# The node tables of three graph layers, written in groups of four and three blocks instead of pairs

**Trace summary.** One profiled execution on the slowest core, in us unless ns is written; L12 is line 12 of the kernel. 1 busy time (PEld: TensorE's weight loads), 2 busy tenths in 40 slices (PEclk: granted clock), 3 DMA queues, 4 the chain that ended last, 5 costly groups with the idle time before them and its releaser, 6 DMA issues. The chain is left out here.

```text
span 13310.7 us, 290803 instructions
## 1 busy us (share of the span) xinstructions
PE 9935.7 (75%) x54305; PEld 6371.3 (48%) x54306; DVE 9002.8 (68%) x35800; ACT 4339.4 (33%) x15653; POOL 8536.2 (64%) x8833
## 2 busy tenths in 40 slices
PE   4645555558888898688888855777777588888887
PEld 4423333334444444444444424555555366666666
DVE  5566666666666666666666666777777677777777
ACT  0000000014444444333333312333333156666653
POOL 0067777766777777377777734777777177777750
PEclk9955555559999999799999976888988588888889
DMA  0133333322233233122222211222223234444430
GB/s 22 39 94 80 80 80 80 80 78 81 78 78 78 78 78 76 39 52 52 52 52 52 52 37 41 54 54 54 54 54 52 43 102 108 108 108 107 108 78 19
DMA packets 622431, 903.90 MB, mean 68 GB/s; under 512 B 309405, under 2 KB 448957, under 8 KB 622132
## 3 DMA queue, kind: packets, MB, share of 16 engines
q0 software_dynamic: 367040, 816.32, 24.5%
q1 hardware_dynamic: 255348, 87.11, 2.6%
HBM read 845.50 MB, written 59.83 MB: 68 GB/s over the span
## 5 line engine op out<-in xcount | busy, mean ns | idle before, releaser
L1397 DVE TENSOR_TENSOR sums<-sums,bank 128x128 f32 (+3 forms) x8800 | 2768.0, 315 | 2737.1 <-PE bank L1275 2505.4
L1184 POOL DMA_INDIRECT conv_got<-rows_conv,conv_record x3520 | 3398.2, 965 | 1285.7 <-issue 949.6
L1275 PE MATMUL bank<-conv_got,conv_hot 128*128 128x128 bf16 (+1 forms) x10560 | 1452.2, 261 | 995.2 <-issue 545.7
L1184 POOL DMA_INDIRECT cos_got<-rows_cos,cos_record x1760 | 1666.3, 947 | 813.6 <-issue 498.2
L1184 POOL DMA_INDIRECT msg_got<-rows_msg,msg_record x1760 | 1733.2, 985 | 672.4 <-issue 527.2
L1184 POOL DMA_INDIRECT gat_got<-rows_gat,gat_record x1760 | 1676.2, 952 | 543.0 <-issue 425.4
L1275 PEld LDWEIGHTS bank<-conv_got,conv_hot 128*128 128x128 bf16 x10560 | 770.5, 110 | 1823.3 <-issue 875.6
L1275 PE MATMUL bank<-gat_got,gat_hot 128*128 128x260 f32 x3520 | 1355.4, 472 | 37.5 <-DVE gat_got L1386 6.7
L1248 PE MATMUL bank<-sums,cos_hotT 128*128 x3520 | 948.6, 356 | 385.1 <-ACT cos_hotT L1438 268.6
L1275 PE MATMUL bank<-msg_got,msg_hot 128*128 128x128 f32 x3520 | 850.8, 324 | 303.5 <-DMA msg_got<-rows_msg,msg_record 223.7
L1460 ACT ACTIVATE gat_got<-gat_got 128x64 f32<-128x64 f32 x3520 | 1024.6, 341 | 0.0
(11 more groups left out here) (351 smaller groups left out, 20511.5 us busy)
## 6 DMA issues: line engine op xcount, KB each, us to landing
conv_got<-rows_conv,conv_record POOLq DMA_INDIRECT x3520
msg_got<-rows_msg,msg_record POOLq DMA_INDIRECT x1760
cos_got<-rows_cos,cos_record POOLq DMA_INDIRECT x1760
gat_got<-rows_gat,gat_record POOLq DMA_INDIRECT x1760
rows_gat<-gat_rows_rows SPq DMA_DIRECT2D x98, 130.0 KB, 2.0
rows_conv<-first_part SPq DMA_DIRECT2D x14, 672.0 KB, 4.4
conv_record<-records_dst SPq DMA_DIRECT2D x440, 16.0 KB
rows_cos<-cos_rows_rows SPq DMA_DIRECT2D x98, 65.0 KB, 1.9
```

Of the source, the lines that this page charges most:

```text
L1184: pool.indirect_dma_start(out=got[:, s, 0:width], out_offset=None, in_=rows, in_offset=bass.IndirectOffsetOnAxis(ap=record[s // HU][:, s % ...
L1275: ins = pe.matmul(bank[banks[s % len(banks)]][:, 0:right.shape[-1]], left, right, start=i == 0, stop=i == split - 1, skip_group_check=spli ...
L1397: dve.tensor_tensor(row, row, bank[banks[s % len(banks)]][:, 0:row.shape[-1]].unsqueeze(1), ALU.add).then_inc(added.handle, 1)
```

**Old kernel.**

| What | Value |
|---|---|
| median of three runs | 13,284.0 us |
| the profiled execution's own time | 13,312.84 us |
| its span in the trace | 13,310.7 us |
| PE, DVE, POOL, ACT busy, share of the span | 75%, 68%, 64%, 33% |
| granted TensorE clock, mean over the span | 0.835 |
| message table: first normalising to last row | 5,385.7 to 5,528 us |
| cosine table | 7,869.1 to 8,134.5 us |
| attention table | 10,441.5 to 10,655 us |

**Computes.**

```python
x = _layernorm(x + conv(x, src, dst, ...))           # two graph convolutions
h = x @ W.T + b                                      # message layer: table "msg", 128 wide
x = _layernorm(x + relu(segment_sum(edge_weight[:, None] * h[src], dst)))
h = x @ kernel                                       # cosine layer: table "cos", 128 + 2 wide
cos = sum(l2norm(h[src]) * l2norm(h[dst]), -1)       # l2norm: h / sqrt(max(sum(h*h), 1e-16))
x = _layernorm(x + segment_sum(h[dst] * softmax_over_src(cos)[:, None], src))
feat = x @ W_fc.T                                    # attention layer: table "gat", 256 + 4 wide
x = _layernorm(x + gru(attend(feat, el, er, src, dst)) @ W_out.T + b_out)
```

**Change tried.**

`table_loop` goes over the blocks in 14 turns of two groups, of four and of three blocks, with `group_turns`. DVE normalises into a staging tile only, and ACT copies that tile back over the nodes. ACT also clears the sums, one fourteenth in each turn; the POOL block is gone. One copy, one addition, one square or one reduction covers a group of three or four blocks; one DMA stores a group. In the cosine stage ACT copies the product to the rows and squares it, and DVE reduces the squares; in the attention stage ACT copies the rows, and DVE keeps the targets. Both groups have tiles of their own; the attention stage has one bank for transposed blocks and seven for products. Three signals get new names. Removed lines of `table_loop` that stand above are left out of the diff.

```diff
@@ -1825,118 +1816,169 @@
         table, width, weights = {"msg": (v["rows_msg"], D, v["w_msgT"]), "cos": (v["rows_cos"], W_COS, v["w_cos"]),
                                  "gat": (v["rows_gat"], W_GAT, v["w_gat"])}[kind]
         cols = weights.shape[-1]
...
-            @block.gpsimd
-            def _(pool):
-                pool.memset(sums[:, 0:NB * {"msg": D, "cos": W_COS, "gat": W_GAT}[kind]], 0.0).then_inc(sums_clear.handle, 1)
-                pool.wait_ge(sums_clear.handle, sums_clear.at(1))
+        cleared = {"msg": D, "cos": W_COS, "gat": W_GAT}[kind] * GROUP_BLOCKS
+        with ExitStack() as scope:
+            flat = [sb(f"{kind}_flat{g}", [P, n, P], F32, scope) for g, (_, n) in enumerate(GROUPS)]
+            staged = [sb(f"{kind}_staged{g}", [P, n, P], F32, scope) for g, (_, n) in enumerate(GROUPS)]
+            rows = [sb(f"{kind}_rows{g}", [P, n, width], F32, scope) for g, (_, n) in enumerate(GROUPS)]
+            if kind == "cos":
+                square = [sb(f"{kind}_square{g}", [P, n, D], F32, scope) for g, (_, n) in enumerate(GROUPS)]
+                length = [sb(f"{kind}_length{g}", [P, n], F32, scope) for g, (_, n) in enumerate(GROUPS)]
+            def turned_bank(g):
+                return bank[7] if kind == "gat" else bank[2 + g]
+            def product_in(g, i):
+                return bank[GROUPS[g][0] + i][:, 0:cols] if kind == "gat" else bank[g][:, i * D:(i + 1) * D]
+            def wait_stored(eng, t, g, first):
+                if not first:
+                    eng.wait_ge(stored[g].handle, stored[g].at(t * 16))
+            with nc.Block() as block:
+                @block.tensor
+                def _(pe):
+                    def turn_nodes(eng, t, g, first):
+                        c = t * 2 + g
+                        pe.wait_ge(block_staged.handle, block_staged.at(c + 1))
+                        if kind == "gat":
+                            if not (first and g == 0):
+                                pe.wait_ge(turned_kept.handle, turned_kept.at(c))
+                        elif not first:
+                            pe.wait_ge(turned_kept.handle, turned_kept.at(c - 1))
+                        for i in range(GROUPS[g][1]):
+                            ins = pe.transpose(turned_bank(g)[:, i * P:(i + 1) * P], staged[g][:, i, :], ident[:, :])
+                        ins.then_inc(block_turned.handle, 1)
+                    def multiply(eng, t, g, first):
+                        c = t * 2 + g
+                        pe.wait_ge(turned_kept.handle, turned_kept.at(c + 1))
                         if not first:
...
+                            taken = {"msg": block_rows, "cos": squared, "gat": target_set}[kind]
+                            pe.wait_ge(taken.handle, taken.at(c - 1))
+                        for i in range(GROUPS[g][1]):
+                            ins = pe.matmul(product_in(g, i), flat[g][:, i, :], weights[:, :], start=True, stop=True)
+                        ins.then_inc(block_product.handle, 1)
+                    group_turns(pe, [(turn_nodes, 0), (multiply, 1)])
+                @block.scalar
+                def _(act):
+                    def keep_turned(eng, t, g, first):
+                        c, n = t * 2 + g, GROUPS[g][1]
+                        act.wait_ge(block_turned.handle, block_turned.at(c + 1))
+                        act.sem_inc(waits_passed.handle, 1)
                         if not first:
...
+                            act.wait_ge(block_product.handle, block_product.at(c - 1))
+                            act.sem_inc(waits_passed.handle, 1)
+                        act.copy(flat[g][:, :, :], turned_bank(g)[:, 0:n * P].rearrange("p (i d) -> p i d", i=n)).then_inc(turned_kept.handle, 1)
+                    def keep_nodes(eng, t, g, first):
+                        act.wait_ge(block_staged.handle, block_staged.at(t * 2 + g + 1))
+                        act.sem_inc(waits_passed.handle, 1)
+                        act.copy(group(nodes, t, g), staged[g][:, :, :]).then_inc(nodes_kept.handle, 1)
+                    def clear_sums(eng, t, g, first):
+                        if g == 0:
+                            act.activation(sums[:, bass.ds(t * cleared, cleared)], ones[:, 0:1].to_broadcast([P, cleared]), ACT.Copy, scale=0.0)
+                    def square_product(eng, t, g, first):
+                        c = t * 2 + g
+                        act.wait_ge(block_product.handle, block_product.at(c + 1))
+                        act.sem_inc(waits_passed.handle, 1)
                         if not first:
...
+                            wait_stored(act, t, g, first)
+                            act.sem_inc(waits_passed.handle, 1)
+                            act.wait_ge(unit_set.handle, unit_set.at(c - 1))
+                            act.sem_inc(waits_passed.handle, 1)
+                        act.copy(rows[g][:, :, 0:D], product_of(g))
+                        act.activation(square[g][:, :, :], product_of(g), ACT.Square).then_inc(squared.handle, 1)
+                    def root(eng, t, g, first):
+                        act.wait_ge(root_in.handle, root_in.at(t * 2 + g + 1))
+                        act.sem_inc(waits_passed.handle, 1)
+                        act.activation(length[g][:, :], length[g][:, :], ACT.Sqrt).then_inc(root_set.handle, 1)
+                    def keep_rows(eng, t, g, first):
+                        act.wait_ge(block_product.handle, block_product.at(t * 2 + g + 1))
+                        act.sem_inc(waits_passed.handle, 1)
                         if not first:
...
+                            wait_stored(act, t, g, first)
+                            act.sem_inc(waits_passed.handle, 1)
+                        for i in range(GROUPS[g][1]):
+                            ins = act.copy(rows[g][:, i, :], product_in(g, i)[:, 0:W_GAT])
+                        ins.then_inc(block_rows.handle, 1)
+                    group_turns(act, [(keep_turned, 0), (keep_nodes, 0), (clear_sums, 0)] + {"msg": [], "cos": [(square_product, 1), (root, 2)],
+                                                                          "gat": [(keep_rows, 1)]}[kind])
+                @block.vector
+                def _(dve):
+                    if kind == "cos":
+                        for g in range(2):
+                            dve.memset(rows[g][:, :, D + 1:], 1.0)
+                    def normalise(eng, t, g, first):
+                        c = t * 2 + g
                         if not first:
...
+                            dve.wait_ge(block_turned.handle, block_turned.at(c - 1))
+                            dve.wait_ge(nodes_kept.handle, nodes_kept.at(c - 1))
+                        for i in range(GROUPS[g][1]):
+                            b = t * GROUP_BLOCKS + GROUPS[g][0] + i
+                            ins = dve.tensor_scalar(staged[g][:, i, :], blk(nodes, b), col(mean, b), col(rstd, b), ALU.subtract, ALU.mult)
+                        ins.then_inc(block_staged.handle, 1)
+                    def add_bias(eng, t, g, first):
+                        dve.wait_ge(block_product.handle, block_product.at(t * 2 + g + 1))
+                        wait_stored(dve, t, g, first)
+                        dve.tensor_tensor(rows[g][:, :, :], product_of(g), over_lanes(v["b_msg_row"], GROUPS[g][1]),
+                                          ALU.add).then_inc(block_rows.handle, 1)
+                    def sum_squares(eng, t, g, first):
+                        c = t * 2 + g
+                        dve.wait_ge(squared.handle, squared.at(c + 1))
+                        dve.tensor_reduce(length[g][:, :], square[g][:, :, :], AX.X, ALU.add).then_inc(chain.handle, 1)
+                        dve.wait_ge(chain.handle, chain.at(c + 1))
+                        dve.tensor_scalar(length[g][:, :], length[g][:, :], 1e-16, None, ALU.max).then_inc(root_in.handle, 1)
+                    def set_unit(eng, t, g, first):
+                        c, n = t * 2 + g, GROUPS[g][1]
+                        dve.wait_ge(root_set.handle, root_set.at(c + 1))
+                        dve.reciprocal(rows[g][:, :, D:D + 1], length[g][:, :].unsqueeze(2)).then_inc(block_rows.handle, 1)
+                        dve.wait_ge(block_rows.handle, block_rows.at(c + 1))
+                        dve.tensor_tensor(group(unit, t, g), rows[g][:, :, 0:D], rows[g][:, :, D:D + 1].to_broadcast([P, n, D]),
+                                          ALU.mult).then_inc(unit_set.handle, 1)
+                    def keep_target(eng, t, g, first):
+                        dve.wait_ge(block_rows.handle, block_rows.at(t * 2 + g + 1))
+                        for i in range(GROUPS[g][1]):
+                            b = t * GROUP_BLOCKS + GROUPS[g][0] + i
+                            ins = dve.tensor_scalar(blk(target, b), product_in(g, i)[:, HID:HID + 2 * HEADS], 1.0, None, ALU.mult)
+                        ins.then_inc(target_set.handle, 1)
```

(85 more changed lines are left out.)

**Effect.** Change in run time: -2.3%.

The changed kernel takes 12,970.7 us (median of four runs, 12,969.9 to 12,972.3) beside 13,282.4 us for the kernel before (now four runs). The ratio is 0.9766, with a 95% interval of 0.9752 to 0.9779: 312 us less. The profiled execution has a span of 12,967.9 us.

What follows compares the result with a forecast made beforehand. The prediction took waits among engines, none full, to bound the three table stages, 633 of 13,284 us. Gains of 79, 110 and 105, together 294 us, gave 12,990 us, 8 in 10 between 12,930 and 13,040.

Steps and rivals of the forecast that it cites:

- three stage gains: Message, cosine and attention table stages, 146, 270 and 217 us before: gains of 79, 110 and 105 us, together 294.
- 79 us forecast: Message stage: from 146 to 67 us, the time of the stage ending the second convolution.
- the like-shaped stage at the end of the second convolution: Stage running 98 blocks in groups of four and three through the same steps: 67 us at clock 0.92.
- 110 us forecast: Cosine stage: 28 groups at 5.4 us give 151, with ends 160 us, down from 270.
- one chain per group: Cosine stage: ACT fills group c's rows after group c-2's store lands, itself waiting on squares of c-1; 5.4 us per group.
- milder rival: Cosine stage: stores land early enough to hide the chain; stage 95 us, kernel 12,925; no chance of its own given.
- 105 us forecast: Attention stage: no store chain; 14 turns of about 7.3 us and ends give 112 us, down from 217.
- the sum: Attention stage, ACT per seven blocks: copies 2.1, clear 1.5, row copies 2.5, with waits for products about 7.3 us.

**Why the prediction was right.**

The prediction was 12,990 us, from 12,930 to 13,040; measured were 12,970.7 us, 312 less than before. The gain was the sum of three stage gains, 294 us. By the traces the stages gained 323 us: all three terms were too small, and no errors cancelled among them. The medians show 312 us, as the trace of before was a long execution.

**The main cause is the size of the groups.** The change writes the tables in groups of four and three blocks, where the kernel before sent pairs through a ring of engines with waits and a store for each block. With the same changed code and groups of one block the kernel took 13,258.8 us: 288 of the 312 us are gone (283, if each is taken beside the kernel before of its own series). In the cosine stage, the largest part, a group of one block took 3.2 us (310 us for 98 groups) and a group of three or four blocks 5.05 us: three and a half times the blocks in 1.6 times the time. What a group saves is mostly not instructions: with the groups kept and every copy, square, addition and reduction of ACT and DVE split into one instruction for each block, the kernel took 12,991.6 us, 21 more. What is left is what a group passes once instead of three or four times, the waits from engine to engine, the store with its landing and a few small steps, and besides that the blocks under way: the two tiles of a kind hold seven blocks in groups and two in groups of one. No run tells these two apart.

**The clear by POOL was the smaller part.** Before the change POOL (GpSimd) cleared the sums of the next walk at the start of each stage; the prediction said that DVE's first instruction beside this clear does not end before it, 10.6, 10.7 and 21.3 us in the three stages. In the kernel before with nothing but the clear moved to ACT the stages lost 10.2, 10.9 and 22.2 us and the kernel 41.5. The Trainium skill, "SBUF — State Buffer", section "Who interferes with whom", says that a VectorE `tensor_scalar`, which this pass is, can run in a mode that takes the port pair shared with GpSimd, and that the one that comes second is then blocked for the whole instruction of the first; by that the pass ends behind the clear, and the trace with POOL clearing in the changed kernel agrees: 10.69 us for a pass begun 0.11 us after a clear of 10.71 us, where such a pass takes 0.34 us elsewhere. With the clear given back to POOL in the changed kernel, that kernel took 13,005.1 us, 34 more, not 43: the 21 us of the attention stage made that stage only 7 us longer, as ACT was rid of 1.72 us in each turn.

**The message stage: 79 us forecast, 88 measured.** It was priced by the like-shaped stage at the end of the second convolution, 67 us, and took 57. The shape was right; that stage has more work on DVE (52 against 44 us busy) and on ACT (43 against 38), which probably is the difference: DVE is busy 77% of the one and 76% of the other. That DVE sets the pace here is borne out by the kernel in which DVE also writes the nodes back: 22 us more work for it made the stage 13 us longer, with DVE busy 66 of 70 us.

**The cosine stage: 110 us forecast, 123 measured.** The step that mattered was right: one chain per group through squares, sum, root, reciprocal and the landing of the store two groups back, 5.4 us forecast, 5.05 measured. Issue and landing of the store were put at 3.2 us and took 3.1 us from a store of four blocks to the copy that waited for it; the median landing is 2.5 us instead of 2.8. The start and end of the stage were put at 9 us and took 4. With four row tiles instead of two, which takes the landing out of this chain, ACT's 70 us of waits for stores vanished, the stage went from 145 to 102 us and the kernel to 12,937.0 us. So the prediction's milder rival, a stage of 95 us because the stores land early, did not hold for the change, but names what is still to be had.

**The attention stage: 105 us forecast, 112 measured.** ACT was said to set the pace with 7.3 us for a turn of seven blocks, 6.1 of work and the rest waits; one turn in the trace takes 7.0 us (from one clear to the next), and the stage takes 104 instead of 112. ACT is the busiest engine with 77 of 104 us, 5.5 us in a turn, so waits are part of the pace as in the sum. Relieved of 1.72 us in a turn by POOL's clear it gave back 14 us, relieved of writing the nodes back 5 us: its work counts there, but not in full.

**What had no effect.** Writing the nodes back on ACT is worth nothing in sum, within the 6 us by which the kernel before differed from series to series: with DVE doing it the kernel took 12,971.1 us, 13 us more in the message stage, where DVE then is busy 66 of 70 us, 5 less in the attention stage, where ACT is the busiest.

**What stays open.** In the message and the attention stage TensorE's granted clock rises from 0.50 and 0.51 (1.2 GHz) to 0.95 and 0.91 (mostly 2.4 GHz), and its busy time halves. With groups of one it stayed at 0.50, with TensorE busy 94 of the 108 us of the message stage. How much of the 51 and 65 us that the groups gain in these two stages comes by the clock, and how much by fewer waits, no run separates. An estimate for the message stage: in the cosine stage of the changed kernel 294 instructions of the same shapes and groups keep TensorE busy 69 us at 0.51, longer than the whole message stage of 57 us; so at 1.2 GHz that stage could hardly be under 69 us, and at least 12 of its 51 us are not to be had without the higher clock. In the cosine stage, with 165 us the largest part, the clock is 0.50 and 0.51 in both, and the gain owes it nothing.

**What to carry to other kernels.**

Where blocks go round a ring of engines and no engine is full, look for what is passed once per block, the waits and the store's landing, and put several blocks behind one signal; fewer instructions were worth little beside that here (21 of 288 us). Then follow each buffer back to what frees it: a chain that closes over the landing of a store is broken by more buffers for that tile alone, and it is worth doing where the timeline shows the engine waiting for it (here 70 of 145 us, and four row tiles in place of two made the stage 102 us). A clear that looks free on an idle POOL may hold up DVE for its whole length (here 10 to 21 us a stage); price moving it by what the new engine has to spare in that stage.

**What the runs showed of the hardware.**

A store's landing grew slowly with its size from the kernel before to the kernel after: 1.5 us for 64 KB and 2.1 for 192 KB of the message rows, 1.9 for 65 KB and 2.5 for 195 KB of the cosine rows (medians from issue to landing). The Trainium skill, "DMA: Bandwidth & Descriptors", section "Anatomy of one DMA — SWDGE (gpsimd) path", gives about 2.0 us as a fixed part, measured for transfers issued by GpSimd; these, issued by SP, land in 1.5 us in all at 64 KB, so the fixed part is smaller here, if the profile's time to landing spans the same steps.

While POOL cleared the sums for 10.71 us and held up a normalising pass of DVE, DVE's own small memset, begun 0.08 us after the clear and just ahead of that pass, took 0.06 us, as in the kernel after without POOL's clear: not every DVE instruction was stopped by POOL.

In the message stage TensorE was granted 1.2 GHz with groups of one (0.50 as the mean of the stage) and mostly 2.4 GHz with groups of four and three (0.95). The same 294 instructions kept it busy 94 us at the lower level and 41 at the higher, in stages of 108 and 57 us. What made the clock rise no run here shows.
